# Two cross-attention layers on eight cores: GpSimd makes the high and middle part of the prepared keys, ScalarE copies the keys once

**Trace summary.** One profiled execution on the slowest core, in us unless ns is written; L12 is line 12 of the kernel. 1 busy time (PEld: TensorE's weight loads), 2 busy tenths in 40 slices (PEclk: granted clock), 3 DMA queues, 4 the chain that ended last, 5 costly groups with the idle time before them and its releaser, 6 DMA issues. The chain is left out here.

```text
span 681.5 us, 14641 instructions; the slowest of 8 cores (669.3 to 681.5 us)
## 1 busy us (share of the span) xinstructions
PE 622.0 (91%) x5189; PEld 388.1 (57%) x5189; DVE 448.9 (66%) x1348; ACT 407.1 (60%) x1038; POOL 165.1 (24%) x225
## 2 busy tenths in 40 slices
PE   4889999999988799999976899999999978998996
PEld 3625555655544566666641456556555545667785
DVE  3587888777861588888878777776888614362412
ACT  2606767777786377777730376776666643584531
POOL 5301203112031376676730031030000008100000
PEclk9967999999999699999965599999999985697999
DMA  4788261593707000000001114505400008000000
GB/s 133 165 213 154 72 160 49 120 245 61 209 28 175 1 2 1 2 1 1 2 2 43 29 44 110 115 11 146 100 2 1 1 1 248 1 1 1 1 1 12
DMA packets 30776, 45.46 MB, mean 67 GB/s; under 512 B 10590, under 2 KB 17638, under 8 KB 30704
## 3 DMA queue, kind: packets, MB, share of 16 engines
q1 hardware_dynamic: 29752, 44.21, 26.5%
q10 hardware_dynamic: 952, 0.32, 0.2%
HBM read 34.12 MB, written 10.00 MB: 65 GB/s over the span
## 5 line engine op out<-in xcount | busy, mean ns | idle before, releaser
L1046 ACT ACTIVATE x_probs<-x_act_ps 128x400 f32<-128x400 f32 (+1 forms) x384 | 177.8, 506 | 61.3 <-PE x_act_ps L892 56.7
L863 PE MATMUL x_dve_ps<-x_k_st,x_q_st 96*100 96x512 bf16 (+1 forms) x384 | 156.7, 421 | 7.7 <-DVE x_o_ps L1102 5.1
L1113 DVE CUSTOM_DVE_ANT_0 x_piece_masked<-x_dve_ps,x_mask_q 100x512 bf16<-100x512 f32 (+1 forms) x192 | 117.9, 656 | 36.6 <-PE x_dve_ps L863 33.9
L1116 DVE TENSOR_REDUCE x_max_parts<-x_dve_ps 100x1 f32<-100x512 f32 (+1 forms) x192 | 116.0, 653 | 32.2 <-PE x_dve_ps L863 29.5
L892 PE MATMUL x_act_ps<-x_q_st,x_k_st 102*128 102x200 bf16 (+1 forms) x768 | 130.0, 253 | 6.0 <-ACT x_k_rest L1014 3.9
L892 PEld LDWEIGHTS x_act_ps<-x_q_st,x_k_st 102*128 102x128 bf16 (+1 forms) x768 | 71.4, 100 | 65.3 <-issue 10.3
L906 PE MATMUL x_o_ps<-x_probs,x_v 128*18 128x200 f32 x1536 | 84.3, 337 | 3.4 <-ACT x_probs L1046 1.9
L863 PEld LDWEIGHTS x_dve_ps<-x_k_st,x_q_st 96*100 96x100 bf16 x384 | 49.7, 130 | 59.0 <-DVE x_max_parts L1113 19.8
L888 PE MATMUL x_act_ps<-x_mask_k,ident_bf 128*128 128x400 bf16 x192 | 65.3, 340 | 0.6 <-ACT x_q_st L1037 0.5
L906 PEld LDWEIGHTS x_o_ps<-x_probs,x_v 128*18 128x18 f32 x1536 | 35.6, 97 | 31.7 <-ACT x_probs L1046 14.2
L1605 ACT ACTIVATE cell_probs<-cell_s_ps,cell_neg_top 100x100 f32<-100x100 f32 x192 | 50.7, 355 | 0.2 <-DVE cell_neg_top L1658 0.2
(11 more groups left out here) (257 smaller groups left out, 999.6 us busy)
## 6 DMA issues: line engine op xcount, KB each, us to landing
x_k_st<-x_k_dram SPq DMA_DIRECT2D x42, 361.0 KB, 7.8
x_k_dram<-x_k_parts SPq DMA_DIRECT2D x24, 361.0 KB, 5.5
x_ctx_raw<-in_ctx SPq DMA_DIRECT2D x8, 704.0 KB
x_k_st<-x_k_dram SPq DMA_DIRECT2D x12, 180.5 KB, 4.9
moe_w<-in_L_ffn_w SPq DMA_DIRECT2D x1, 2048.0 KB, 10.0
x_q_st<-x_q_dram SPq DMA_DIRECT2D x36, 50.0 KB, 2.4
x_q_dram<-x_q_par SPq DMA_DIRECT2D x6, 150.0 KB, 1.9
cell_Wq<-in_L_ffn_Wq SPq DMA_DIRECT2D x1, 384.0 KB
```

Of the source, the lines that this page charges most:

```text
L863: nc.tensor.matmul(dve_bank(("max", n, i))[0:S, 0:w], q_st[r][0:SPLIT, h // 2, (h % 2) * S:(h % 2) * S + S], k_st[r][0:SPLIT, h // 2, c0:c ...
L1046: nc.scalar.activation(probs[i % (2 * GROUP)][0:k, :], act_bank(("exp", n, i))[0:k, 0:4 * S], ACT.Exp, scale=SCALE).then_inc(xs.exp_out, 1)
L1113: nc.vector.tensor_tensor_reduce(piece_masked[:, i % 2, 0:w], piece, mask_q[:, c0:c0 + w], 1.0, LEAST, ALU.add, ALU.max, max_parts[:, h, j ...
L1116: nc.vector.tensor_reduce(max_parts[:, h, j:j + 1], piece, AX_X, ALU.max).then_inc(xs.max_out, 1)
```

**Old kernel.**

| what | value |
|---|---|
| time, median of 3 runs | 683.68 us (680.24 to 684.00) |
| the profiled execution | 683.17 us, span 681.5 us on the slowest core (core 3) |
| spans of the eight cores | 669.3 to 681.5 us |
| mean granted TensorE clock of the cores | 0.911 (slowest core) to 0.937 |
| busy: TensorE, weight loads | 622.0 us (91%), 388.1 us (57%) |
| busy: VectorE, ScalarE, GpSimd | 448.9 us (66%), 407.1 us (60%), 165.1 us (24%) |

**Reference program.**

```python
# x: (32, 100, 128), ctx_1024: (32, 1444, 128), float32
def _L0_xattn_ref(x1, x2, wq, wk, wv, wo, bo):
    HEADS, HEAD_DIM = 16, 8
    SCALE = HEAD_DIM ** (-0.5)
    q = (x1 @ wq.T).reshape(b, n, HEADS, HEAD_DIM).transpose(0, 2, 1, 3)
    k = (x2 @ wk.T).reshape(b, m, HEADS, HEAD_DIM).transpose(0, 2, 1, 3)
    v = (x2 @ wv.T).reshape(b, m, HEADS, HEAD_DIM).transpose(0, 2, 1, 3)
    dots = jnp.einsum('bhnd,bhmd->bhnm', q, k) * SCALE
    attn = jax.nn.softmax(dots, axis=-1)
    out = jnp.einsum('bhnm,bhmd->bhnd', attn, v)
    return out.transpose(0, 2, 1, 3).reshape(b, n, DIM) @ wo.T + bo
...
x = x + jnp.tanh(g_xattn[0]) * _L0_xattn_ref(_layernorm(x, axis=-1), ctx_1024, ...)
x = x + jnp.tanh(g_ffn[0]) * _L0_ffn_ref(_layernorm(x, axis=-1), ...)
x = x + jnp.tanh(g_xattn[1]) * _L1_xattn_ref(_layernorm(x, axis=-1), ctx_1024, ctx_1024, mask_SxS2_bk0, ...)
x = x + jnp.tanh(g_ffn[1]) * _L1_ffn_ref(_layernorm(x, axis=-1), ...)
```

**Change tried.** For n = 2 to 7 ScalarE used to read each key piece's bank twice (high part as bf16, then the full key as f32), GpSimd subtracted, ScalarE copied the middle part three slots later, and GpSimd subtracted again. Now ScalarE copies the full key once into `k_rest`, and GpSimd makes the high part, the rest, the middle part and the low part from it, one after the other. The wait for the store of the previous sequence's keys moves from ScalarE to GpSimd; the bank is free after the one copy. The first two sequences stay as they were.

```diff
     def write_k(self, sp, n, k_parts, parts=WHOLE_K):
-        made = ((self.prep_out, n * 9 + 6), (self.mid_out, n * 3 + 3), (self.low_out, n * 3 + 3))
+        high = (self.prep_out, n * 9 + 6) if n < 2 else (self.high_out, (n - 2) * 3 + 3)
+        made = (high, (self.mid_out, n * 3 + 3), (self.low_out, n * 3 + 3))
...
                 def low(n):
                     for j, (c0, w) in enumerate(COLS):
                         if n > 1:
-                            pool.wait_ge(xs.full_out, (n - 2) * 3 + j + 1)
+                            if j == 0:
+                                xs.await_k_written(pool, n - 1)
+                            pool.wait_ge(xs.prep_out, n * PREP + 4 + j)
+                            nc.gpsimd.tensor_copy(k_parts[:, 0, c0:c0 + w], k_rest[:, c0:c0 + w]).then_inc(xs.high_out, 1)
+                            pool.wait_ge(xs.high_out, (n - 2) * 3 + j + 1)
                             nc.gpsimd.tensor_tensor(k_rest[:, c0:c0 + w], k_rest[:, c0:c0 + w], k_parts[:, 0, c0:c0 + w],
                                                     ALU.subtract).then_inc(xs.rest_out, 1)
+                            pool.wait_ge(xs.rest_out, n * 3 + j + 1)
+                            nc.gpsimd.tensor_copy(k_parts[:, 1, c0:c0 + w], k_rest[:, c0:c0 + w]).then_inc(xs.mid_out, 1)
                         pool.wait_ge(xs.mid_out, n * 3 + j + 1)
                         nc.gpsimd.tensor_tensor(k_parts[:, 2, c0:c0 + w], k_rest[:, c0:c0 + w], k_parts[:, 1, c0:c0 + w],
                                                 ALU.subtract).then_inc(xs.low_out, 1)
...
@@ TensorE, before it fills a bank that a key step used
-                        elif 3 <= i < 6:
-                            pe.wait_ge(xs.full_out, (n - 2) * 3 + i - 2)
                         else:
                             pe.wait_ge(xs.prep_out, n * PREP + i + 1)
...
@@ ScalarE
                     elif m < 6:
-                        if m == 3 and n > 0:
-                            xs.await_k_written(act, n - 1)
-                        ins = nc.scalar.copy(k_parts[:, 0, c0:c0 + w], bank[:, 0:w])
                         if n > 1:
-                            ins.then_inc(xs.prep_out, 1)
                             act.wait_ge(xs.low_out, n * 3)
-                            nc.scalar.copy(k_rest[:, c0:c0 + w], bank[:, 0:w]).then_inc(xs.full_out, 1)
-                            return
+                            ins = nc.scalar.copy(k_rest[:, c0:c0 + w], bank[:, 0:w])
+                        else:
+                            if m == 3 and n > 0:
+                                xs.await_k_written(act, n - 1)
+                            ins = nc.scalar.copy(k_parts[:, 0, c0:c0 + w], bank[:, 0:w])
...
                         if prepared_at(b, s) is not None:
                             prep(b + 2, prepared_at(b, s))
-                        if part_at(b, s - 3) is not None:
-                            middle(b + 2, part_at(b, s - 3))
```

More of the change, by code:

```diff
@@ L273, in __init__ @@
         self.prep_out = sem("prep_out")
-        self.full_out = sem("full_out")
+        self.high_out = sem("high_out")
         self.rest_out = sem("rest_out")
@@ L573, in prepared_at @@
             return SPACED.index(s) if prepares(b) and s in SPACED else None
-        def part_at(b, s, j_first=3):
-            m = prepared_at(b, s)
-            return m - j_first if m is not None and j_first <= m < j_first + 3 else None
         def turn_slots(b):
```

**Effect.** Faster: a run takes 1.6% less time than it did.

The changed kernel takes 670.8 us (median of 4 runs, 670.53 to 672.43) beside 683.24 us for the kernel before (median of 4, 680.24 to 684.00): a ratio of 0.9835, interval 0.9816 to 0.9855. 680.5 us had been forecast. In some executions one die runs slower at a lower clock; the executions counted here, in all medians and ratios, are those outside that state.

The account below looks back on a forecast made before the run. TensorE was taken to bound the cross layers. 683.7 us less 3.5 in the first layer, nothing in the second and no GpSimd charge gave 680.2, stated as 680.5 us since another core may set the end; range 675.5 to 686.

Parts of the forecast that it names:

- another core may set the end: End of the kernel: a core other than the one reckoned may finish last; it moved the forecast from 680.2 to 680.5 us.
- Expecting nothing in the second cross layer: Second cross layer: TensorE, busy 24.99 of 25 us in the preparing stretch, has no idle time to give back, so no gain.
- The direct term: First cross layer: most of TensorE's 3.9 us of waits for the second copy goes, with part of the rest: 3.5 us.
- a bank held through two copies: First cross layer: score products wait 12 times, 3.9 us in all, because the bank comes free only after ScalarE's second copy.
- GpSimd's work was charged nothing: GpSimd's 36 added copies: each piece's chain of four, 4.6 us, ends well before the keys are wanted, so no charge.
- the bound taken: Price of a GpSimd copy: no row gave it, so it was bounded by the same-size subtraction, 1.16 us.
- waits for VectorE, at no price: Some of the saving may turn into waits for VectorE, which is 81% busy; no size was given.
- its rival, on the reductions: GpSimd's 42 us of extra traffic stretches VectorE's reductions alongside by a fifth, costing up to 8 us: 688 us; slower 0.11.

**Why the prediction was wrong.**

**The main cause of the measured 12.4 us is TensorE's clock in the last block, which the change does not touch.** On the slowest core the same expert-block products took 100.9 us before, at a mean granted clock of 0.84, and 91.9 us after, at 0.95: 9.0 of the 12.7 us between the two profiled spans. The clock is at 0.50, which is 1.2 GHz, for 34.1 us as the block opens before, with 6.8 us more later in it, and for 13.7 us after. It falls, from 1.00, in the thin stretch between the last attention sum of the second cross layer and the block's first score product (TensorE busy 4.84 of 8.60 us).

**The length of that spell depends on when TensorE arrives, not on who copies the keys.** The kernel before with nine repeated mask products near the end of the second cross layer, 1.5 us more work, took 678.0 us beside 683.1 us; all eight profiled cores then had the 13.7 us spell. With 21 repeated (3.4 us more) it took 686.5 us beside 683.9 us, and the spells of 20.5 and 34.1 us were back on seven cores. The changed kernel with 16 repeated (2.6 us more) took 681.5 us: seven of its ten executions had cores at a mean clock of 0.914 to 0.916, close to the 0.910 to 0.914 of cores seen with the 34.1 us spell, and its profiled one had a core with 20.5 us. With 18 repeated it took 674.9 us, no core was below 0.926, and the longest spell profiled was 17.1 us. What sorts the cores is by how much the fall of the clock comes ahead of the block's first score product. In 64 cores of eight kernels, a lead of 5.3 to 7.9 us went with 13.7 us (39 cores), 8.44 to 8.56 us with 20.5 us (9), 8.58 to 8.63 us with 34.1 us (6) and 8.64 to 8.95 us with 17.1 us (10). Seven of eight cores of the kernel before stood at 8.44 to 8.62 us, none of the changed kernel did. Why so small a difference turns 20.5 into 34.1 us was not found. The gain is luck of position, then, and the kernel before has it now and then: in six of 28 executions it took 675.5 to 678.6 us, without a core below a mean clock of 0.922.

The Trainium skill (TensorE: Matmul & The Clock Gate, Part 1) says that the point at which the clock changes differs from run to run, with the phase at which the kernel's start meets the hardware's activity monitor. Cores of one kernel, all with the same program, do differ here (13.7, 20.5 and 34.1 us); no run shows that phase itself. Its estimate that the ramp costs under 1% of a typical kernel is no guide to spells later in a kernel: the long one of the last block, with the second that goes with it, cost 9.0 us of 681.5, or 1.3%.

**The step that failed.** The prediction took the kernel to be shorter by what TensorE no longer waits for in the first cross layer, and left every later stage as it was, the clock in it too: 680.2 us. The rows of before had the spread in sight: spans of 669.3 to 681.5 us with the lowest mean clock on the slowest core, while the metric is the slowest core. The forecast named "another core may set the end" as 0.3 us; it was the largest term. The low end of the range, 675.5 us, had no room for it. Expecting nothing in the second cross layer missed too: the slowest core's stretch there went from 172.1 to 170.1 us with TensorE busy for 98% of both. Most of that is the clock again: its mean there is 0.92 and then 0.93, and the one core of the kernel before that had 0.93 already took 170.6 us. Some 0.5 us is left for the change.

**The direct term was about right in size.** The claim was that of 3.9 us in which TensorE waits for ScalarE's second copy most would go, 3.5 us. Those waits did go, and with ScalarE's two copies put back beside GpSimd's the first cross layer was 162.8 us against 158.9 us without (means of the cores): the copies were worth 3.9 us.

**The reason given for it was half right.** The prediction laid it to a bank held through two copies. With the bank given free after one copy, but both copies still on ScalarE, the layer took 163.1 us, not less than the 161.4 of before: TensorE then waited 7.2 us at the value product for exponentials behind the two copies, which held ScalarE 0.16 us longer as a pair. The load in ScalarE's queue is the cost, though ScalarE is idle a quarter of the time.

**GpSimd's work was charged nothing and cost 1.4 us.** The keys were never late, as claimed, and a cast copy took 0.61 us there, half of the bound taken. But ScalarE's old copies together with GpSimd's new ones made the layer 162.8 us against 161.4 before. Small VectorE operations are held to the end of a GpSimd subtraction beside them (0.94 us in place of 0.17 in the split of the maxima, 0.94 in place of 0.21 in a cast of the queries just ahead of it), and TensorE waits 4.1 us for that split where it waited 1.7. On four of eight cores the clock was at 0.50 for 3.4 us right behind the first of these waits; that one brings the other is not shown. The prediction allowed for waits for VectorE, at no price, and had an effect of GpSimd on VectorE only as its rival, on the reductions; those read PSUM and kept their mean (0.653 us before, 0.654 after). The net in the first layer is 3.9 - 1.4 = 2.5 us, as the means say (161.4 to 158.9). The Trainium skill (GPSIMD Engine Reference, Specifications) has GpSimd's SBUF interface shared with VectorE, with contention for some kinds of VectorE operation. The trace shows such contention; whether the operations caught are of the kinds named it does not show.

So of the 12.7 us between the two slowest cores, 2.1 are the first layer's and follow from the change's design, 9.0 are the clock in the expert block, and 2.0 the second layer's, of which some 1.5 go with the clock. A kernel without any of the change, shifted by 1.5 us of added work, had the expert block's products at 91.5 us too.

**What to carry to other kernels.**

Where cores with the same work differ in span and mean clock, list the spells at half clock by core and stage before forecasting: a shift of a microsecond or two ahead of a thin stretch of TensorE can be worth more than the work removed, in either direction, and is no property of the edit. Test it by adding a little full-clock work ahead of the stretch; if the kernel gets faster, the gain of the edit is to be judged by the stage that it touches. A queue of copies ahead of an operation that TensorE needs costs even on an engine that is idle a quarter of the time, and moving them to GpSimd costs a part back through VectorE's small SBUF operations.

**What the runs showed of the hardware that was not expected.**

- The spells at half clock come in few lengths: 13.7, 17.1, 20.5 and 34.1 us at the opening of the expert block, in 64 of 64 core records, and the lead of the fall over the block's first score product sorts them: the step from 20.5 to 34.1 us lies between 8.56 and 8.58 us, that from 34.1 to 17.1 us between 8.63 and 8.64 us.
- The clock stayed at half with TensorE busy for 29.77 of 34.10 us (slowest core before).
- The products of the expert block took 91.0 to 93.1 us with a spell of 13.7 us (where no stretch at 0.81 followed) and 101 us with one of 34.1 us, which always came with a second one of 6.8 us.
- In two kernels (the changed one with 16 mask products repeated, and with ScalarE's copies put back) cores 6 and 7 ran for 44.7 to 47.7 us at a steady granted clock of 0.81 with TensorE busy nearly throughout, from about 65 us into the block. The block's products took 96.5 to 97.4 us there, against 91.0 to 93.1 us on the other six cores. The Trainium skill (TensorE: Matmul & The Clock Gate, Part 1) has a peak-current limit take the whole die to 13/16 of the clock once three of its cores run dense matmuls: the level agrees (0.81), but cores 4 and 5 of the same die stood at 1.00 meanwhile (628 to 652 us, 16 repeated) with TensorE as busy. No run here shows what brings it on.
- GpSimd's cast copy of 128x512 took 0.61 us and its subtraction of the same size 1.16 us.
